# More of the shared expert's steps ahead of the routed tiles in the last stage

### What is the reference?

```python
logits = flat @ router_w.T + router_bias
scores = jax.nn.softmax(logits, axis=-1)
topk_scores, topk_idx = jax.lax.top_k(scores, 4)
topk_scores = topk_scores / topk_scores.sum(axis=-1, keepdims=True)   # clipped at 1e-12
h = silu(einsum('nd,ehd->neh', flat, gate_w)) * einsum('nd,ehd->neh', flat, up_w)
expert_out = einsum('neh,edh->ned', h, down_w)
sel = take_along_axis(expert_out, topk_idx[:, :, None], axis=1)
out = (sel * topk_scores[:, :, None]).sum(axis=1)
out = out + silu(flat @ sgate_w.T) * (flat @ sup_w.T) @ sdown_w.T     # the shared expert
x = x + out
```

### What was edited?

24 of the 32 shared steps stand ahead of the tiles, and 8 behind them. GpSimd issues the second half's first twelve row transfers in the front part: each pair waits for the gated product of one of the added steps and no longer for tiles. The other 52 wait for tiles in the same manner as before, with nine more transfers in front of the tile that each waits for. Behind the tiles VectorE adds rows from the first step on, and no longer from the fifth: the rows of chunks 4 and 5 between the steps, the rows of chunks 6 and 7 behind them.

```diff
     steps = CHUNKS * shared
-    pre = steps * 2 // 4
+    pre = steps * 3 // 4
@@ gpsimd, the row transfers
-                    if h == 1 and g >= 4:
-                        pool.wait_ge(ykept.sem, ykept.done(g - 4))
+                    if h == 1 and g < 12 and g % 2 == 0:
+                        pool.wait_ge(hidden.sem, hidden.done(pre - 7 + g // 2))
+                    if h == 1 and g >= 13:
+                        pool.wait_ge(ykept.sem, ykept.done(g - 13))
@@ vector, shared_steps
-                    if rows and t >= lo + shared:
-                        for g in range((t - shared) * TPC * top // shared, (t - shared + 1) * TPC * top // shared):
+                    if rows:
+                        for g in range(HALF * top + (t - lo) * TPC, HALF * top + (t - lo + 1) * TPC):
                             add_row(g)
@@ vector, behind the last shared step
-            for g in range((steps - shared) * TPC * top // shared, 2 * HALF * top):
+            for g in range(HALF * top + (steps - pre) * TPC, 2 * HALF * top):
                 add_row(g)
```

### What did one profiled run look like?

How to read it: one execution, slowest core, us unless ns; L and a number is a source line. 1 busy time by engine, 2 the same in 40 slices (tenths; PEclk the granted TensorE clock), 3 DMA queues, 4 the chain that set the end, 5 groups by cost and what they waited for, 6 DMA issues and landing times. The chain is left out here.

```text
span 2138.6 us, 36941 instructions
## 1 busy us (share of the span) xinstructions
PE 1510.9 (71%) x10634; PEld 1244.8 (58%) x10636; DVE 1085.1 (51%) x3291; ACT 936.7 (44%) x2180; POOL 988.6 (46%) x1352
## 2 busy tenths in 40 slices
PE   2006991499995278885405974999999876899982
PEld 2006991477995157775304972767777654677761
DVE  3401225654222757777401224788777655545663
ACT  0002440275331167885002433677765453566640
POOL 1274551385553231220174545675553375574656
PEclk9999995599997589998557995999999897999996
DMA  5815872021773133330122316443333314365632
GB/s 119 359 55 143 231 209 87 29 95 56 217 211 119 58 98 90 99 87 13 32 85 83 96 45 170 133 122 108 100 100 99 86 45 161 104 179 150 176 94 63
DMA packets 210390, 246.04 MB, mean 115 GB/s; under 512 B 35936, under 2 KB 168416, under 8 KB 208800
## 3 DMA queue, kind: packets, MB, share of 16 engines
q1 hardware_dynamic: 188832, 199.22, 32.3%
q0 software_dynamic: 21376, 44.61, 6.3%
HBM read 150.15 MB, written 93.58 MB: 114 GB/s over the span
## 5 line engine op out<-in xcount | busy, mean ns | idle before, releaser
L931 POOL DMA_INDIRECT out_rows<-m_yr,ids x220 | 211.2, 960 | 237.2 <-DVE ids L1115 192.0
L1058 ACT ACTIVATE m_hf<-m_psu,m_b 128x256 f32<-128x256 f32 x284 | 116.7, 470 | 362.2 <-PE m_psu L1000 362.2
L543 POOL DMA_INDIRECT in_rows<-Y,sent_to x192 | 199.5, 1039 | 151.1 <-issue 57.6
L1013 PEld LDWEIGHTS m_psy<-m_raw,m_hf 128*128 128x128 f32 x1760 | 213.3, 192 | 5.5
L1000 PE MATMUL m_psu<-m_xt,m_raw 128*128 128x256 f32 x880 | 213.4, 386 | 2.2 <-DVE m_xt L1104 1.2
L1013 PE MATMUL m_psy<-m_raw,m_hf 128*128 128x128 f32 x1760 | 213.7, 275 | 0.0
L3072 DVE TENSOR_REDUCE a_mx<-a_pss 128x4 f32<-128x512 f32 x256 | 173.1, 679 | 58.4 <-PE a_pss L2815 56.8
L987 PE MATMUL m_pst<-ident,select 128*128 128x128 f32 x220 | 42.9, 277 | 202.4 <-DMA select<-in_rows 200.5
L1000 PEld LDWEIGHTS m_psu<-m_xt,m_raw 128*128 128x128 f32 x880 | 161.8, 194 | 21.3 <-issue 3.1
L2984 ACT ACTIVATE Y<-a_psx 128x512 f32<-128x512 f32 x256 | 151.1, 597 | 32.9 <-PE a_psx L2832 31.0
L1330 POOL DMA_INDIRECT plain<-out_rows,sent_to x128 | 123.2, 963 | 86.7 <-DMA out_rows<-m_yr 42.3
(11 more groups left out here) (425 smaller groups left out, 3578.7 us busy)
## 6 DMA issues: line engine op xcount, KB each, us to landing
m_raw<-in_L0f_w SPq DMA_DIRECT2D x41, 512.0 KB, 3.8
m_raw<-in_L0x_w SPq DMA_DIRECT2D x39, 512.0 KB
in_rows<-xn SPq DMA_DIRECT2D x7, 2448.0 KB, 34.2
select<-in_rows SPq DMA_DIRECT2D x110, 136.0 KB
a_ring<-mov_long SPq DMA_DIRECT2D x384, 32.0 KB
a_stat<-stat_long SPq DMA_DIRECT2D x48, 256.0 KB, 4.1
plain<-in_rows SPq DMA_DIRECT2D x96, 128.0 KB
out_rows<-m_yr SPq DMA_DIRECT2D x96, 128.0 KB
```

Source lines behind the costliest of these rows:

```text
L543: pool.indirect_dma_start(k.in_rows[:], bass.IndirectOffsetOnAxis(ap=k.sent_to[:, j, i:i + 1], axis=0), rows[:, i], None).then_inc(sem, 16)
L931: pool.indirect_dma_start(k.out_rows[:], bass.IndirectOffsetOnAxis(ap=k.ids[:, n:n + 1], axis=0), yr[:, b % OUT, i], None).then_inc(y_out[ ...
L1013: last = pe.matmul(psy[b % 2][:, D * i:D * i + D], hf[:, b % 2, f * B + D * i:f * B + D * i + D], raw[:, v, UP + f * D:UP + f * D + D], st ...
L1058: last = act.activation(hf[:, b % 2, part], psu[b % 2][:, part], func, bias=b1[:, v, f:f + 1])
```

### What were the times without the change?

| | |
|---|---|
| times, three runs | 2160.12, 2158.67, 2142.32 us |
| the profiled execution | 2140.38 us, span 2138.6 us |
| busy, share of the span | PE 71%, VectorE 51%, GpSimd 46%, ScalarE 44% |
| granted TensorE clock, mean | 0.876 |
| the stage of the change | about 1774 to 2139 us of the span |

### What happened to the run time?

The edit cost 0.8% of the run time.

The changed kernel took 2169.4 us against 2158.5 us, medians of 18 runs each. The ratio of the times is 1.008, with a 95% interval of 1.0045 to 1.0115: slower, by about 17 us (10 to 25). The ratio leaves out two slow runs of the changed kernel (2200.54 and 2210.99 us) and is that of the mean times, 2172.6 against 2155.4 us, so it is larger than what the two medians give.

The account below looks back on a forecast made before the run. Uncovered steps ahead of the tiles and GpSimd's gather stream behind them were taken to bound the last stage. +19 - 1.5 = +17.5 us, less up to 1 us, on 2158.67 us: forecast 2174 us, range 2157 to 2184.

Parts of the forecast that it names:

- GpSimd sets the end, so eight steps taken away behind the tiles give back nothing, or 1 to 2 us: Behind the tiles: GpSimd's 64 gathers, 1.28 us each, keep their length with 8 steps; at most 1 to 2 us return.
- The up to 1 us that the sum gave back in the tail: Behind the tiles: an allowance of up to 1 us less, taken off the +17.5 us.
- nothing ahead of the tiles covers the steps, and eight cost 19 us: Ahead of the tiles: tile work follows the last step on every engine; four undisturbed steps took 9.53 us, eight cost 19.
- the twelve moved row transfers don't shorten the tiles: In the tiles: no gain from moving transfers forward, as TensorE was busy 19.73 of 20 us while GpSimd was sending.
- the tiles' first 10 us get a better clock, worth 1 to 2 us: Start of the tiles: eight dense steps just before may lift the granted clock of 0.73, for 1 to 2 us.
- The forecast's rival: Front: added steps fill TensorE's holes, 16.2 of 58 us, leaving +3 us, about 2161 us; no chance of its own given.
- The sum: Whole kernel: +19 - 1.5 = +17.5 us, less up to 1 us in the tail, on 2158.67 us: 2175 us.

### Why was the prediction right, and where its terms were off?

**The main cause.** The added steps ahead of the tiles have nothing beside them to hide under, and the steps taken away behind the tiles were already hidden. The first tile starts 21.9 us later (89.8 us from the start of the stage against 68.0 us), and GpSimd's 64 gathers behind the tiles take 80.9 us against 80.8 us. With the split changed alone the stage was 389.6 us, with both changes 388.1 us, with neither 364.4 us.

**Forecast: GpSimd sets the end, so eight steps taken away behind the tiles give back nothing, or 1 to 2 us.** Right. With eight steps left out behind the tiles and nothing put ahead, the stage took 363.7 us against 364.4 us. The gathers go one behind the other, most of them 0.94 us and 0.30 us of issue, and from the first to the start of the 64th they took 80.3 to 82.1 us in all seven profiles, whether 16, 12 or 8 shared steps ran beside them. The up to 1 us that the sum gave back in the tail did not appear in the changed kernel.

**Forecast: nothing ahead of the tiles covers the steps, and eight cost 19 us.** The mechanism was right. The size was low: the start of the tiles moved by 21.9 us. The term left out was the exponential of the routing: ScalarE's exponential with its table loads, two times 1.28 us, and VectorE's scaling of the gates that hangs on it. In the kernel before it stood behind the last step of the front, where it costs 0.9 us (7.80 us from the last gate activation to the first tile, 6.94 us without it). With more steps behind it, it broke their pace, and eight took 23.8 us. With the exponential and the scaling moved behind the added steps these took 19.5 us, near the forecast size, and the tiles began 87.5 us into the stage, 19.5 us later than in the kernel before and 2.4 us earlier than in the changed one. How much belongs to the table loads and how much to the scaling is open, as no run moved one of them alone. The Trainium skill, page "ScalarE: Activation LUTs", section "What ACT_TABLE_LOAD costs", puts one table load at about 1283 ns; the trace agrees, with 1.28 us for each.

**Forecast: the twelve moved row transfers don't shorten the tiles.** Right: moved alone, they left the tiles at 206.1 us against 206.7 us and the stage at 363.5 us against 364.4 us.

**Forecast: the tiles' first 10 us get a better clock, worth 1 to 2 us.** This step failed. The granted clock there was 0.68 against 0.73, and the tiles took 207.1 us against 206.7 us. The stretch ahead was denser, as forecast: TensorE was busy 16.43 us of the final 22 us, and 13.49 us in the kernel before. But the busy steps did not come last, as the drain of the last chunk and the loading of the tiles' addresses (1.77 us of issue) come in either split. With 20 steps ahead the tiles' first 10 us ran at 1.00 behind the same drain, and the tiles took 205.7 us. That is 1.0 us less than before, but the tiles of the other profiles took 206.1 to 207.7 us, and not in the order of their clocks (206.5 us at 0.69 in one, 207.7 us at 0.74 in another). So a gain of about 1 us is possible and not shown, and why the clock held in that run is open.

**The forecast's rival: the added steps fill the 16 us in which TensorE idles in the front.** It did not happen. Four added steps cost 13.2 us and eight cost 23.7 us, so not even the first four fell into idle time. TensorE's waits in the old front are for VectorE: 6.7 us for copies of a chunk's sum, 4.2 us for one product and 4.2 us for the split of products, and VectorE's order has the routing's operations between them. Each engine has one order, and an added step comes behind all of these waits.

**The sum.** 17.5 us were forecast: 19 for the steps, less 1.5 for the clock. The stage became 23.7 us longer: 21.9 us ahead of the tiles, 0.4 us in them, where 1.5 us were to come back, and 1.3 us in the wait for the first gather, which the forecast did not have. All three differences point the same way. The forecast time, 2174 us, was 5 us above the measured median, and the ratio of the times, 17 us (10 to 25), agrees with the forecast. That is closer than the terms deserve, and in part luck: the time before alone varies by 30 us from run to run (2142.03 to 2172.14 us). Grouped by eye, 6 of the 18 times before lie at 2142 to 2147 us and 12 at 2154 to 2172 us, and of those after 11 at 2162 to 2176 us, 5 at 2183 to 2189 us and 2 above 2200 us. From mean to mean the change costs 22.5 us in the lower groups and 25.5 us in the next ones, an estimate near the stage's 23.7 us. The kernel before had fewer of its runs in the lower group, 6 of 18 against 11 of 18, and that made the ratio smaller.

**Left open.** The wait from the last tile row to the first gather was 4.3 to 5.0 us in the three runs with 24 steps ahead and 3.0 to 3.3 us in the four others. It is the landing of the last tile store. No run takes apart why it is 1.3 us longer.

### What carries over to other kernels?

Before moving work from the end to the front of a stage, ask which engine sets the end. If a serial stream of another engine does (here 64 gathers in 81 us), the moved work was free where it stood, and costs its full length where it goes. No run here shortened that stream or started it earlier, which is what is left to try. And look at what stood between the old last step and the next part: the exponential with its table loads and the scaling behind it cost 0.9 us in the drain and 4.3 us between steps.

### What did the runs show of the hardware that was not expected?

The last stage started 1774 to 1791 us into the span in seven profiles, with the same instructions ahead of it. The difference arises in the attention stage, which begins near 1300 us: from the start of its first score matmul to that of its last it took 440.4 us in the kernel before and 461.1 us in the changed one. The stretch ahead of it left TensorE little to do, 3.39 us of 20 from 1290 us on in the kernel before. Windows of the kernel before:

```profile
1330.00:1350.00 20.00, 19.05 (x172) 13.84 (x172) 12.03 (x35) 10.95 (x23) 7.53 (x15) 0.78 0.22 70
1350.00:1370.00 20.00, 19.15 (x204) 14.45 (x197) 16.13 (x48) 14.65 (x33) 14.57 (x35) 1.00 0.55 154
```

And of the kernel after:

```profile
1330.00:1350.00 20.00, 20.00 (x125) 14.84 (x124) 9.58 (x28) 7.55 (x15) 4.72 (x10) 0.50 0.19 62
1350.00:1370.00 20.00, 20.00 (x122) 14.48 (x120) 9.16 (x27) 8.55 (x19) 8.85 (x19) 0.50 0.44 116
1370.00:1390.00 20.00, 20.00 (x127) 15.13 (x125) 9.77 (x27) 8.67 (x19) 6.20 (x17) 0.50 0.19 63
1390.00:1410.00 20.00, 19.31 (x206) 14.05 (x206) 16.42 (x47) 13.71 (x31) 16.12 (x35) 0.97 0.46 120
```

In the second, TensorE was busy 20.00 of 20 us three times over and the granted clock stayed at 0.50, the 1.2 GHz level, until about 1390 us. In the first it was back at 1.00, the 2.4 GHz level, by 1350 us. Three of the seven profiles showed the early return and four a return after 1370 us. One of the three, the run with the moved row transfers alone, met the same later: from 1700 to 1740 us TensorE was busy 40.00 of 40 us at 0.50, where the kernel before was at 0.90 and 1.00, and its last stage started at 1785.42 us. The Trainium skill, page "TensorE: Matmul & The Clock Gate", section "What's actually happening", has the engine at half clock when idle and at full clock when busy; here 60 us in which TensorE was busy without a gap did not bring the full clock back in the changed kernel, while the kernel before had it back after a window with 19.05 of 20 us busy. What decides between the two is open. The 20.7 us between the two attention stages are two thirds of the 30 us over which the times of the kernel before spread, and as much as the effect under study, which is why the stage was compared and not the span.
